# Language-model tower on one core: front end with halved gathers, transposed q and k, and stacks built through DRAM

### Which function is being tuned?

```python
low = A.T[x]                                     # x [4, 512], low [4, 512, 16]
h = jnp.einsum('bsr,dr->bsd', low, B) * 2        # D = 1024
h = h + attn(_layernorm(h), Wqk_w, Wqk_b, Wv_w, Wv_b, Wo_w, Wo_b)
h = h + ffn(_layernorm(h), gate_q, gate_s, up_q, up_s, down_q, down_s)   # I = 3584, groups of 128

# attn
qk = (x @ Wqk_w.T + Wqk_b).reshape(b, n, 8, 16, 2)
q, k = qk[..., 0], qk[..., 1]                    # both transposed to b h n d
v = (x @ Wv_w.T + Wv_b).reshape(b, n, 8, 16)     # transposed likewise
scores = jnp.einsum('bhqd,bhkd->bhqk', q, k)
attn = softmax(scores) / 128 ** 0.5
out = einsum('bhsl,bhlv->bhsv', attn, v) @ Wo_w.T + Wo_b
```

### What does the change do?

The gathers and everything on them up to the scaled stack are done in two halves of eight tiles. The variance comes from plain f32 transposes of `low` and an f32 matmul with the Gram matrix, and no longer from the bf16 stack; the maximum over partitions comes from a transpose and a reduction instead of a partition all-reduce on POOL. q and k are made already transposed, one sequence (512 tokens) wide, split into three parts on [128, 512] tiles, written to a DRAM tensor `qkd`, and read back from there, 16 rows for each part and term, as the stacks `qT` and `kT`. Sequences 0 and 1 are projected and split ahead of the head units, sequences 2 and 3 within units 0 to 6; the loads for sequence 0 come as heads 0 to 3 and 4 to 7. The loop over `qkv_slot` is gone.

```diff
+        qkd = nc.dram_tensor("qkd", (NB, 2, 3, P, S), BF16, kind="Internal").ap()
@@ sync
+            def store_parts(i):
+                sp.wait_ge(part3_made, i + 1)
+                sp.dma_start(qkd[i // 2, i % 2].rearrange("j p s -> p j s"), part[:, i % 2, :, :])\
+                    .then_inc(qk_out[i % 2], 16)
+            def load_stack(i, h0, h1, signal):
+                b, x = i // 2, i % 2
+                sp.wait_ge(qk_out[i % 2], 16 * (b + 1))
+                dst = (qT, kT)[x][:, b * H + h0:b * H + h1, :]
+                for r, j in enumerate(((0, 0, 0, 1, 1, 2), (0, 1, 2, 0, 1, 0))[x]):
+                    sp.dma_start(dst[r * E:(r + 1) * E], qkd[b, x, j].rearrange("(h e) s -> e h s", h=H)[:, h0:h1, :])\
+                        .then_inc(signal, 16)
+            store_parts(0)
+            store_parts(1)
+            for i in range(2):
+                load_stack(i, 0, 4, qk_in[0])
+            for i in range(2):
+                load_stack(i, 4, 8, qk_in0b)
+            store_parts(2)
+            store_parts(3)
+            for i in range(2, 4):
+                load_stack(i, 0, H, qk_in[1])
+            for b in range(2, NB):
+                for i in range(2 * b, 2 * b + 2):
+                    store_parts(i)
+                for i in range(2 * b, 2 * b + 2):
+                    load_stack(i, 0, H, qk_in[b])
@@ gpsimd
-            pool.partition_all_reduce(sall[:, 0:2], smax[:, 0:2], P, bass.bass_isa.ReduceOp.max)\
-                .then_inc(sall_made, 1)
-            pool.tensor_tensor(rs1[:, :], rs1[:, :], mhalf[:, :], ALU.pow).then_inc(rstd1_made, 1)
+            def rstd1(f):
+                pool.wait_ge(var1_made, f + 1)
+                v = rs1[:, f * 8:f * 8 + 8]
+                pool.tensor_tensor(v, v, mhalf[:, f * 8:f * 8 + 8], ALU.pow).then_inc(rstd1_made, 1)
+            def low_part(i):
+                pool.wait_ge(part2_made, i + 1)
+                pool.tensor_tensor(part[:, i % 2, 2, :], res[:, i % 2, :], part[:, i % 2, 1, :],
+                                   ALU.subtract).then_inc(part3_made, 1)
+            gather(0, 8)
+            gather(8, 13)
+            rstd1(0)
+            gather(13, NT)
+            low_part(0)
+            low_part(1)
+            rstd1(1)
+            low_part(2)
+            low_part(3)
@@ gpsimd, head_slot
+                if 1 <= u <= 6 and (u - 1) % 3 < 2:
+                    low_part(4 + (u - 1) // 3 * 2 + (u - 1) % 3)
@@ scalar
+            def high(i, k):
+                act.wait_ge(qkv_ps, i // 2 * 3 + i % 2 + 1)
+                if i >= 2:
+                    act.wait_ge(qk_out[i % 2], 16 * (i // 2))
+                act.activation(part[:, i % 2, 0, :], bank(k), ACT.Copy).then_inc(part1_made, 1)
+            def mid(i):
+                act.wait_ge(res1_made, i + 1)
+                act.activation(part[:, i % 2, 1, :], res[:, i % 2, :], ACT.Copy).then_inc(part2_made, 1)
+            copy_lowT(0)
+            copy_stack(0, lowTs, 0, 6)
+            high(0, 7)
+            high(1, 2)
+            mid(0)
+            mid(1)
+            copy_lowT(1)
+            high(2, 1)
+            high(3, 2)
+            mid(2)
+            mid(3)
+            copy_stack(1, lowTs, 1, 6)
+            copy_stack(2, lowTs0, 0, 4)
+            copy_stack(3, lowTs0, 1, 5)
@@ scalar, head_slot
+                if u == 6:
+                    for r in range(2):
+                        act.wait_ge(qk_out[r], 16 * NB)
+                if 1 <= u <= 6 and (u - 1) % 3 < 2:
+                    mid(4 + (u - 1) // 3 * 2 + (u - 1) % 3)
...
+                if u < 6 and u % 3 < 2:
+                    high(4 + u // 3 * 2 + u % 3, 7)
@@ vector
+            var1(0)
...
+            scaled_stack(0)
+            dve.wait_ge(Bs_in, 16 * TERMS)
+            residue(0, 7)
+            residue(1, 2)
+            values(0, 6)
+            residue(2, 1)
+            residue(3, 2)
+            values(1, 7)
+            var1(1)
+            scaled_stack(1)
+            for f in range(2):
+                dve.wait_ge(lstackT_ps, f + 1)
+                low_stack(low[:, :, :], f)
@@ tensor
+            def project(b, m, k):
+                x = lowTs[0:KX, b * S:(b + 1) * S]
+                if m < 2:
+                    pe.matmul(bank(k), Ms[0:KX, m * HD:(m + 1) * HD], x, start=True, stop=True).then_inc(qkv_ps, 1)
+                else:
+                    for t in range(TB):
+                        i = pe.matmul(bank(k)[:, t * HD:(t + 1) * HD], x[:, t * P:(t + 1) * P],
+                                      Ms[0:KX, 2 * HD:3 * HD], start=True, stop=True)
+                    i.then_inc(qkv_ps, 1)
@@ tensor, head_slot
+                if u < NU and u % H == 0:
+                    pe.wait_ge(qk_in[u // H], 16 * 2 * TERMS)
+                if u == 4:
+                    pe.wait_ge(qk_in0b, 16 * 2 * TERMS)
...
+                if u < 6:
+                    if u:
+                        pe.wait_ge(res1_made, 4 + (u // 3) * 2 + min(u % 3, 2))
+                        pe.wait_ge(v_made, 2 + u // 3)
+                    project(2 + u // 3, u % 3, 7)
```

More of the change, by code:

```diff
@@ L100, in lm_tower_kernel @@
         Bs = hres[:, NT - 1, 0:D // 2].bitcast(BF16)
[L101 to L107, removed]
+        MC = 3 * HD
+        Ms = sums[:, 768:768 + MC // 2].bitcast(BF16)
+        lowTs = sums[:, D:2 * D].bitcast(BF16)
+        lowT = flat[0:R, 5120:5120 + D]
+        rows24 = hres[:, 2:5, :].rearrange("p a c -> p (a c)")
+        part = rows24[:, 0:3 * S].bitcast(BF16).rearrange("p (n j c) -> p n j c", n=2, j=3)
+        res = rows24[:, 3 * S:5 * S].rearrange("p (n c) -> p n c", n=2)
         exa = flat[:, 0:HG * TB * S].rearrange("p (n k s) -> p n k s", n=HG, k=TB)
@@ L172, in lm_tower_kernel @@
         sall_in = sem("sall_in")
-        low_in = sem("low_in")
+        low_in = [sem("low_in0"), sem("low_in1")]
+        lowT_ps = sem("lowT_ps")
+        lowT_made = sem("lowT_made")
+        M_made = sem("M_made")
+        smaxT_ps = sem("smaxT_ps")
+        smaxT_step = sem("smaxT_step")
+        sall_ps = sem("sall_ps")
+        qkv_M_ps = sem("qkv_M_ps")
+        Bsb_in = sem("Bsb_in")
+        ones_in = sem("ones_in")
+        ones2_set = sem("ones2_set")
+        qk_out = [sem("qk_out0"), sem("qk_out1")]
+        qk_in = [sem(f"qk_in{b}") for b in range(NB)]
+        qk_in0b = sem("qk_in0b")
         ident_step = sem("ident_step")
-        ones_set = sem("ones_set")
+        mhalf_set = sem("mhalf_set")
+        lstack_ones = sem("lstack_ones")
+        vx_ones = sem("vx_ones")
         smax_made = sem("smax_made")
@@ L351, in _ @@
                 sp.dma_start(Bs[g * R:(g + 1) * R, :], Bparts[:, j, :]).then_inc(Bs_in, 16)
-            sp.wait_ge(chain, 14)
-            for g, j in enumerate((0, 1, 2, 0, 1, 0)):
+            sp.wait_ge(ones2_set, 1)
+            sp.dma_start(kT[KS:KM, :, :], ones2[:, :].unsqueeze(1).broadcast_to([2, NU, S])).then_inc(ones_in, 16)
+            sp.wait_ge(chain, 13)
+            for g, j in ((0, 0), (2, 2), (4, 1)):
                 sp.dma_start(Ms[g * R:(g + 1) * R, :], Mparts[:, j, :]).then_inc(Ms_in, 16)
@@ L436, in _, with gather @@
-            tiles(pool, qkv_slot, 4, 3)
+            def gather(t0, t1):
+                for t in range(t0, t1):
+                    pool.indirect_dma_start(out=low[:, t, :], out_offset=None, in_=A_T,
+                                            in_offset=bass.IndirectOffsetOnAxis(ap=ids_sb[:, t:t + 1], axis=0))\
+                        .then_inc(low_in[t // 8], 16)
+            def rstd1(f):
+                pool.wait_ge(var1_made, f + 1)
+                v = rs1[:, f * 8:f * 8 + 8]
+                pool.tensor_tensor(v, v, mhalf[:, f * 8:f * 8 + 8], ALU.pow).then_inc(rstd1_made, 1)
@@ L528, in _ @@
                 .then_inc(Bc_made, 1)
[L529 to L552, removed]
@@ L554, in _, with copy_lowT, copy_stack @@
-            tiles(act, qkv_slot, 4, 3)
+            def copy_lowT(f):
+                act.wait_ge(lowT_ps, f + 1)
+                act.activation(lowT, bank(4, 2)[0:R].rearrange("p a c -> p (a c)"), ACT.Copy).then_inc(lowT_made, 1)
+            def copy_stack(n, dst, f, k):
+                act.wait_ge(lstackT_ps, n + 1)
+                act.activation(dst[0:KX, f * 1024:(f + 1) * 1024], bankb(k)[0:KX, :], ACT.Copy)\
+                    .then_inc(lowTs_made, 1)
+            def high(i, k):
[3 more added lines that the diff above has]
+                act.activation(part[:, i % 2, 0, :], bank(k), ACT.Copy).then_inc(part1_made, 1)
@@ new lines, in mid @@
+            def mid(i):
+                act.wait_ge(res1_made, i + 1)
+                act.activation(part[:, i % 2, 1, :], res[:, i % 2, :], ACT.Copy).then_inc(part2_made, 1)
+            act.wait_ge(chain, 13)
+            for g, j in ((1, 1), (3, 0), (5, 0)):
+                act.dma_start(Ms[g * R:(g + 1) * R, :], Mparts[:, j, :]).then_inc(Ms_in, 16)
+            copy_lowT(0)
[4 more added lines that the diff above has]
+            mid(1)
```

(140 more changed lines are left out.)

141 lines of the change are left out of this document (45 added, 96 removed).

### Where does the old version spend its time?

How to read it: one execution, slowest core, us unless ns; L and a number is a source line. 1 busy time by engine, 2 the same in 40 slices (tenths; PEclk the granted TensorE clock), 3 DMA queues, 4 the chain that set the end, 5 groups by cost and what they waited for, 6 DMA issues and landing times.

```text
span 1494.3 us, 21463 instructions
## 1 busy us (share of the span) xinstructions
PE 1399.0 (94%) x6784; PEld 639.8 (43%) x6784; DVE 998.3 (67%) x1559; ACT 1112.6 (74%) x1223; POOL 372.2 (25%) x501
## 2 busy tenths in 40 slices
PE   3478888799999999999999999999999999999997
PEld 1343324434444444444444444444444444444445
DVE  5778746626666666666666666666666666666666
ACT  0467867787777877777877778777787777877773
POOL 4311111212222122221222212222122221222218
PEclk7769999899999999999999999999999999999998
DMA  3000002401110111001111011110111101111326
GB/s 78 29 1 1 1 0 113 157 27 43 43 40 31 42 42 42 29 27 42 42 42 42 28 42 42 42 32 24 42 42 42 42 28 42 42 42 38 118 113 225
DMA packets 25648, 72.59 MB, mean 49 GB/s; under 512 B 5024, under 2 KB 6401, under 8 KB 25614
## 3 DMA queue, kind: packets, MB, share of 16 engines
q1 hardware_dynamic: 25102, 72.02, 14.1%
q0 software_dynamic: 512, 0.13, 0.1%
HBM read 55.08 MB, written 16.78 MB: 48 GB/s over the span
## 4 chain that ended last, share of the span: by engine, by line
PE 84%; ACT 5%; POOL 3%; DVE 3%; issue 3%; ACTq 0%; DMA 0%; POOLq 0%; DVEq 0%
PE banks L1167 26%; PE banks L1168 26%; PE banks L1154 25%; PE banks L1053 2%; PE banks L1040 2%; ACT sums L631 1%; PE banks L1029 1%; PE banks L1111 1%; POOL low L413 1%; ACT xT L577 1%; POOL wreg L521 1%; ACT hres L621 1%; POOL xT L521 1%; ACT hres L574 1%; PE banks L1065 1%
## 5 line engine op out<-in xcount | busy, mean ns | idle before, releaser
L915 DVE SCALAR_TENSOR_TENSOR hres<-banks,cur,hres 128x512 f32<-128x512 f32 x864 | 630.6, 748 | 320.8 <-PE banks L1154 319.9
L1167 PE MATMUL banks<-xT,wreg 128*128 128x512 f16 x1792 | 681.3, 380 | 3.6 <-DVE xT L869 1.4
L1168 PE MATMUL banks<-xT,wreg 128*128 128x512 f16 x1792 | 680.8, 380 | 0.0
L591 ACT ACTIVATE banks<-banks,cur 128x1024 f32<-128x1024 f32 x392 | 426.6, 1088 | 160.1 <-PE banks L1168 159.4
L1154 PE MATMUL banks<-zT,wreg 128*128 128x512 f16 x1792 | 533.9, 380 | 0.0
L594 ACT ACTIVATE banks<-banks,cur 128x1024 f32<-128x1024 f32 x392 | 426.6, 1088 | 80.0 <-PE banks L1168 79.6
L1167 PEld LDWEIGHTS banks<-xT,wreg 128*128 128x128 f16 x1792 | 175.2, 98 | 228.8 <-DVE sums L931 9.9
L1154 PEld LDWEIGHTS banks<-zT,wreg 128*128 128x128 f16 x1792 | 175.5, 98 | 206.3
L1168 PEld LDWEIGHTS banks<-xT,wreg 128*128 128x128 f16 x1792 | 175.7, 98 | 205.8 <-issue 1.5
L469 POOL CAST zT<-sums 128x512 f16<-128x512 f32 x112 | 68.5, 612 | 723.1 <-DVE sums L931 723.1
L471 POOL TENSOR_TENSOR zT<-sums,zT 128x512 f16<-128x512 f32 x112 | 129.6, 1158 | 9.0
(11 more groups left out here) (146 smaller groups left out, 674.0 us busy)
## 6 DMA issues: line engine op xcount, KB each, us to landing
qst<-gu_q SPq DMA_DIRECT2D x56, 512.0 KB, 3.3
qst<-dn_q SPq DMA_DIRECT2D x28, 512.0 KB, 4.4
hkeep<-hres SPq DMA_DIRECT2D x16, 512.0 KB, 2.6
xT<-hkeep SPq DMA_DIRECT2D x8, 512.0 KB, 7.0
out<-xT SPq DMA_DIRECT2D x16, 256.0 KB, 2.7
wreg<-hkeep SPq DMA_DIRECT2D x5, 512.0 KB, 7.9
out<-wreg SPq DMA_DIRECT2D x10, 256.0 KB, 2.0
wreg<-wqkv_T SPq DMA_DIRECT2D x1, 1536.0 KB, 7.2
```

What stands on the lines that cost most here:

```text
L591: act.activation(bank(0, 2), bank(0, 2), ACT.Copy, scale=cur[:, a, k:k + 1])\
L915: dve.scalar_tensor_tensor(out=av, in0=ps, scalar=sc, in1=av, op0=ALU.mult, op1=ALU.add)\
L1167: pe.matmul(bank(2 * m + h), w, xT[:, 2 * p + h, k, 0, :], start=(k == 0), stop=False, skip_group_check=k > 0)
L1168: pe.matmul(bank(2 * m + h), w, xT[:, 2 * p + h, k, 1, :], start=False, stop=True, skip_group_check=k > 0)\
```

### What were the times without the change?

| | |
|---|---|
| median of 3 runs | 1496.09 us (1494.19 to 1496.49) |
| the profiled execution | 1496.12 us, span 1494.3 us |
| PE / DVE / ACT / POOL busy | 94% / 67% / 74% / 25% of the span |
| granted TensorE clock, mean | 0.97 |
| last gather ends | 23.94 us |
| first projection of a tile (L1003) starts | 46.85 us |
| first score matmul (L1029) starts | 92.21 us |
| PE busy and clock, 60 to 80 us | 12.42 of 20 us, 0.84 |
| PE busy and clock, 80 to 100 us | 14.21 of 20 us, 0.67 |
| PE busy and clock, 120 to 140 us | 18.33 of 20 us, 1.00 |

### What was predicted before the run?

The stretch ahead of the head units was taken as bound by a serial chain, not one engine. Units start 45 us earlier, less 8 inside them and 1 for the clock: 36 us gained, 1460 us, range 1448 to 1476.

### Faster or slower?

The edit saved 0.88% of the run time.

The kernel takes 1482.41 us (median of 4 runs, 1482.24 to 1483.64) where the kernel before takes 1496.24 beside it (1494.19 to 1496.49): a ratio of 0.9912, with a 95% interval of 0.9895 to 0.9929. That is 13.8 us or 0.9% faster, where 36 us were forecast, and outside the range given. The profiled execution has a span of 1480.4 us.

A forecast was written before the change was run, and what follows sets the result against it.

The forecast's parts named there:

- head units that start 45 us earlier: Start of the head units: first unit at about 47 us, where the first score matmul started at 92.21 us.
- 1 for the clock: Head units: 1 to 2 us lost to a slower clock after an idler front; 1 used in the sum.
- the term of 8 us: Inside the units: eight ACT copies (4.8 us), six PE projections and stores landing before unit 6 cost 8 us together.
- 5.77 us ahead of the all-reduce: Front chain: issue gap ahead of the partition all-reduce, 5.77 us, expected to go with the all-reduce.
- 4.15 ahead of the power: Front chain: issue gap ahead of the power, 4.15 us, expected to go with the all-reduce.
- Start of the units at 47 us: After the front: first store near 33 us, two stores about 4, twelve loads 7.3, landing 2; first unit about 47.
- terms for the first store (14, 7, 3, 5 and 6 us): Front: gathers issued by 14 us, variance 7, power 3, stacking, transposing and copying 5, projection, split and third part 6.
- its 7 us: Front: about 7 us from the first half of the gathers being issued to the first variance.
- pace of 3.67 us for six: Stack loads for heads 0 to 3: twelve issued at the rate of six small ones, 7.3 us, plus 2 to land.
- the danger that each might hold the queue for 4.84 us: DRAM detour: 60 stack loads take 290 us, last stack near 330, kernel about 1640 us; chance of slower 0.04.

### Why the forecast had the right sign and the wrong size

**The main cause.** The forecast was 1460 us: head units that start 45 us earlier, less 8 us given back inside them and 1 for the clock. The change starts them 34.45 us earlier, and of the lead at unit 0's maximum, 34.04 us, it gives back 21.6 by the last unit. The step that failed most is the term of 8 us. Some 14 us of what is given back are one wait, for which the forecast had no term: ahead of unit 6 ACT waits until the three output-bias rows have landed, and their load stands last in the sync queue, behind all stack loads. It was issued from 90.2 us on and landed at 99.2; ACT stood for 15.7 us and PE for 13.2. With that wait replaced by one for the split of the bias, which is all that the overwritten buffer needs, the kernel takes 1466.97 us instead of 1482.41; some 1.5 of these 15.4 us lie ahead of the wait, where that run was a little faster too. With the wait kept and the three loads issued ahead of the last twelve stack loads it takes 1467.77.

**The all-reduce and POOL's gaps.** The forecast took away 5.77 us ahead of the all-reduce and 4.15 ahead of the power. Right in the outcome: the power now starts within 0.1 us of the end of the variance. What took the 4.15 us away was not separated. Between variance and power of the kernel before, DVE also ran the four steps that split the output bias (32.68 to 36.56 us, the power starting at 36.98), and the change moved these away as well.

**Start of the units at 47 us.** Wrong by 10.8 us: it was 57.76. The forecast summed one path, gather to first stack landed, and let the units start with that. Its terms for the first store (14, 7, 3, 5 and 6 us) add to 35 and not to the 33 it used; it was issued at 38.49. Two parts of the path failed. First, the first variance was ready at 28.5 us and not 21, while the steps from there to the store took 10 us and not 14. In front of ACT's copy of the transposed gathers stood a wait for the last part of M and three DMA issues (20.58 to 22.71 us); with those three moved to the sync queue the power, and the first score matmul with it, came 4.33 us earlier. Another 3.6 us were the sixteen small f32 matmul passes with the Gram matrix, which the forecast did not list in its 7 us; they ran at half clock, and the same sixteen for the second half took 1.95 us at full clock. Second, the units don't start when the first stacks land. The last of the first twelve stack loads was issued by about 47 us, and such a load landed 2.3 us later. But before the first score matmul PE, ACT and DVE had still to finish the second half of the front: the second variance (from 44.2 us), power, scaled stack, both raw stacks, three sets of transposes and their copies, and the last of ACT's copies (`tab`) ended at 57.5 us. That this chain bound the start and not the loads was seen when two POOL memsets were moved out of it: from the second power to the first score matmul it took 11.13 us instead of 12.49, and the units began 0.65 us earlier although the stack loads went out 0.7 us later. One piece of that chain comes from the DRAM detour itself. ACT may not write the parts of the next sequence before the first stores have landed (39.60 to 42.20 us), and the second variance stands behind that work in DVE's program, though PE had finished its Gram products at 40.7. What another order would give was not tried.

**Loads at the pace of 3.67 us for six.** The pace was right or a little pessimistic: 24 took 11.54 us, 0.48 each, and the danger that each might hold the queue for 4.84 us did not come true. What was missed is that the landing gets slower when the engines are full: 2.3 us for the first 24 loads of 64 KB, 6.0 for the 36 of 128 KB, and the last of the three bias rows, 2 KB each, needed 7.6 us when issued behind the last stack loads and 2.9 when issued ahead of them.

**8 us given back inside the units, and 1 for the clock.** The sum failed at the wait ahead of unit 6. The forecast named a wait there, but only for the stores. In the kernel the same `if` has three further conditions, which the excerpt of the diff does not show, and one of them, the bias rows, was the last in the queue. The rest of the give-back was of the right order: 5.0 us over units 0 to 5, about 2 at the store (with the wait on the bias rows shortened, unit 6's maximum still came 5.96 us after unit 5's, where it was 3.91 before the change), and in the changed kernel 1.9 at unit 7, where PE came back to half clock after its pause (most of that is part of the 14 us above, as it was 0.35 with the wait shortened). But the reason was wrong. With the projections and splits left out of the units the five intervals took 21.53 us, and with them 22.58, both at half clock; before the change they took 17.54, at a clock of 0.67 over these units. So that work costs about 1 us at half clock. The other 4.0 us are left to the clock and to the bias split on DVE, whose shares stay open; that the clock is not all is seen from two units that ran at full clock with work inside them and took 4.5 us each, where later ones take 3.64. A filler of matmuls in PE's idle time raised the clock to full by 48 us, but it was at 0.50 again by 56, so it settled nothing.

**The sum.** 34.04 us at unit 0's maximum, less 5.04 for units 0 to 5, less 14.95 for unit 6, less 1.64 for the units behind it is 12.41; the spans differ by 13.9. The other 1.5 us are in the output stage, where the f32 pass behind each bias matmul took 1.56 to 1.92 us at first in the kernel before, at a clock of 0.57, and 1.02 in the changed one, at full clock. No part of the forecast had named that gain.

### What carries over to other kernels?

When loads are moved through a queue that issues in program order, list everything that stands behind them and who waits for it: a 6 KB load that the forecast did not name cost some 14 us, where the projections and splits moved into the units cost about 1. A wait that protects a buffer should name the last reader of that buffer, not the end of everything derived from it. And a stage starts when its longest prerequisite ends: halving the work ahead of it helps only as far as the second half isn't a prerequisite too.

### What did the runs show of the hardware?

**A POOL instruction can hold a short DVE step until it ends.** A DVE cast of 128x128 from f32 took 0.23 us alone, 1.06 beside a POOL subtraction and 1.58 beside a memset of 128x1920 that itself took 1.75; it ended within 0.1 us of the memset (51.28 and 51.20). With the memset moved it took 0.23 again. The memset took 1.76 us with no DVE step beside it, so it was not slowed itself. A DVE subtraction with both inputs in SBUF took its usual 0.29 us while that memset was starting, and a DVE step with two tensor inputs took 1.25 instead of 0.29 beside the POOL subtraction. The Trainium skill, page "SBUF — State Buffer", section "Who interferes with whom", has this: the two engines share a port pair that is locked for an instruction, casts can contend in general, and an instruction with two SBUF inputs only against a POOL instruction that reads. The trace agrees in all three; only the cast beside the memset was put to a test by moving the memset, the other two rest on what ran at the same time. The kernel before had the same thing, unnoticed in the forecast: its cast of 128x256 at 40.42 us took 1.53 us beside the same memset, and 0.29 elsewhere.

**The stack loads filled the DMA engines at a low rate.** They move pieces of 1 KB from DRAM into 16 partitions each, and from 58 to 84 us the engines were full (share 1.09) at 160 GB/s, where they moved 368 GB/s with the weight loads between 4 and 8 us (share 1.06). Whether it is the size of the pieces or the few partitions was not tested. The load of the bias rows, which landed in 2.9 us when issued ahead of twelve stack loads, took 7.6 behind them.

**A DMA issue costs its sequencer.** Three loads held ACT for 2.1 us, and with the wait ahead of them the chain for 4.3. The Trainium skill, page "DMA: Bandwidth & Descriptors", section "Issuing engines are not separate DMA queues", says that issuing from several engines saves only the sequencer's time. The trace agrees that the sequencer's time is what is at stake: the three issues took 2.1 us of ACT's and each landed some 2 us later. Here the second sequencer was the one in the critical chain, so moving the issues to SP won.

**A busy PE stayed at half clock for long.** In the changed kernel PE was busy for 23.8 of 26 us in units 0 to 5, with the granted clock at 0.50 (1.2 GHz) throughout. With the bias wait shortened, the same with filler matmuls, and the same with two POOL memsets moved, it was granted 1.00 (2.4 GHz) for some 7 us between 69 and 78 us, in the midst of the same units, and lost it again; with the bias rows issued earlier it had 1.00 from about 74 to 88. With the three loads into `Ms` moved off ACT, and with no work in the units, it stayed at 0.50 to 80 us. No run shows why they differ.
